# Attention maxima in four groups formed 19 steps later, and PSUM banks shared four for scores and two for side tiles

## The diff under test

Score banks go from three to four and side banks from three to two. The maxima of an image are ordered in four groups of 32 tiles, one for each half of the queries and four heads, instead of two groups of 64, and each group has its own transposed row tile and DMA. They are formed 19 steps later: steps 0 to 18 of a slot make the last 76 tiles of its own image, steps 19 to 31 the first 52 of the next. The prologue therefore makes 52 maximum tiles and one row tile instead of 128 and two, and the last slot, which made none, makes 76. The query operand is stored by halves, and is loaded with 12 transfers for a head group where there were 6; TensorE waits for the constants after the prologue, not before.

```diff
@@ ...
 QUAD = 4
 SLOTS = 4
 STEPS = 32
-SIDES = 3
-RING = 3
+SIDES = 2
+RING = 4
 HEADS = STEPS * 4
 TOKENS_AT = (3, 19)
 BACK_AT = (5, 22)
 WOUT_AT = (6, 23)
 EXP_AT = (28, 12)
 SUM_AT = (30, 14)
-ROWS_AT = (17, 1)
+MAX_AT = 19
+ROWS_AT = (27, 3, 11, 19)
+GROUP = 32
+LOADS = 16 * (2 * len(Q_TERMS) + len(K_TERMS))
 def side_work(k, first, last):
     post = not first
     work = []
     if post:
-        if k == ROWS_AT[1]:
-            work.append(("rows", 1))
         for n in range(4):
             if k == TOKENS_AT[0] + n:
                 work.append(("tokens", 1, n))
@@ ...
-    if not last:
-        if k == ROWS_AT[0]:
-            work.append(("rows", 0))
-        work += [("max", n) for n in range(QUAD * k, QUAD * k + QUAD)]
+    ahead = k >= MAX_AT
+    if not ahead or not last:
+        n = QUAD * ((k - MAX_AT) % STEPS)
+        work += [("max", n + i, int(ahead)) for i in range(QUAD)]
+    for j in range(4):
+        if k == ROWS_AT[j] and (j or not last):
+            work.append(("rows", j))
     return work
+LEAD = QUAD * (STEPS - MAX_AT)
+
+
+def tile_of(n):
+
+    j, rest = divmod(n, GROUP)
+    half, quad = divmod(j, 2)
+    s, rest = divmod(rest, 8)
+    i, h = divmod(rest, 2)
+    return QUAD * quad + s, QUAD * half + i, h
+
+
 TAIL = ([("tokens", 1, n) for n in range(4)] + [("back", 0), ("wout", 0), ("back", 1), ("wout", 1)])
 def phase_attn(nc, K, D, X):
-    SIDE0 = MAX_UNITS + 2
...
@@ ...
-        row_in = [[m.sem(f"row_in{u}{z}") for z in range(2)] for u in range(2)]
+        row_in = [[m.sem(f"row_in{u}{j}") for j in range(4)] for u in range(2)]
...
                 def load(b, u, z):
-                    for side_of, (dst, terms) in enumerate(((qo[u], Q_TERMS), (ko[u], K_TERMS))):
-                        for i, t in enumerate(terms):
-                            sp.dma_start(dst[DH * i:DH * i + DH, QUAD * z:QUAD * z + QUAD, :],
-                                         D["qk"][side_of, t, 64 * z:64 * z + 64, bass.ds(b * N, N)]
+                    heads = slice(QUAD * z, QUAD * z + QUAD)
+                    for i, t in enumerate(Q_TERMS):
+                        for half in range(2):
+                            sp.dma_start(qo[u][DH * i:DH * i + DH, half, heads, :],
+                                         D["qk"][0, t, 64 * z:64 * z + 64, bass.ds(b * N + half * CH, CH)]
                                          .rearrange("(s d) n -> d s n", d=DH)).then_inc(op_in[u][z], 16)
-
-                def rows(b, u, z):
-
-                    sp.wait_ge(row_ready, 2 * b + z + 1)
+                    for i, t in enumerate(K_TERMS):
+                        sp.dma_start(ko[u][DH * i:DH * i + DH, heads, :],
+                                     D["qk"][1, t, 64 * z:64 * z + 64, bass.ds(b * N, N)]
+                                     .rearrange("(s d) n -> d s n", d=DH)).then_inc(op_in[u][z], 16)
+
+                def rows(b, u, j):
+
+                    half, quad = divmod(j, 2)
+                    sp.wait_ge(row_ready, 4 * b + j + 1)
                     for t in range(3):
-                        sp.dma_start(qo[u][KQ + t:KQ + t + 1, QUAD * z:QUAD * z + QUAD, :], mrow[z][:, t, :])\
-                          .then_inc(row_in[u][z], 16)
+                        sp.dma_start(qo[u][KQ + t:KQ + t + 1, half, QUAD * quad:QUAD * quad + QUAD, :],
+                                     mrow[j][:, t, :]).then_inc(row_in[u][j], 16)
                 def values_of(b, u):
                     sp.dma_start(rvt[u][:, :, :], D["u"][:, bass.ds(8 * b, 8), C:C + RVW]).then_inc(rv_in[u], 16)
@@ ...
                 values_of(0, 0)
                 for z in range(2):
                     load(1, 1, z)
-                for z in range(2):
-                    rows(0, 0, z)
+                rows(0, 0, 0)
                 def slot(b, u, last):
                     if not last and not is_first(b):
                         sp.wait_ge(s_ready, HEADS * b)
-                        load(b + 1, 1 - u, 1)
+                        for z in range(2):
+                            load(b + 1, 1 - u, z)
                     if not last:
                         wait_if(sp, pv_done, 32 * b)
                         values_of(b + 1, 1 - u)
                     if not is_first(b):
-                        rows(b, u, 1)
                         if not isinstance(b, int) or b > 1:
                             sp.wait_ge(side_ready, side_at(b - 1, ("back", 1)))
                         search_of(b - 1, 1)
-                        sp.wait_ge(side_ready, side_at(b, ("back", 0), last))
+                    rows(b, u, 1)
+
+
+                    rows(b, u, 2)
+                    search_of(b, 0)
+                    rows(b, u, 3)
                     if not last:
                         rows(b + 1, 1 - u, 0)
-                    search_of(b, 0)
-                    if not isinstance(b, int) or b < B - 2:
-
-                        sp.wait_ge(s_ready, HEADS * b + 96)
-                        load(b + 2, u, 0)
                 over(sp, B, slot)
                 sp.wait_ge(side_ready, side_at(B - 1, ("back", 1), True))
@@ ...
             @block.tensor
             def _(pe):
                 pe.wait_ge(w_in, 16)
-                pe.wait_ge(const_ready, 2)
-
                 def fill(w, b, u, free, bank):
                     wait_if(pe, side_saved, free)
                     kind = w[0]
                     if kind == "max":
-                        s, rest = divmod(w[1], 16)
-                        i, h = divmod(rest, 2)
-                        return pe.matmul(side[bank][:, :], qo[1 - u][0:KQ, s, i * C:(i + 1) * C],
-                                         ko[1 - u][0:KQ, s, h * CH:(h + 1) * CH], start=True, stop=True)
+                        s, i, h = tile_of(w[1])
+                        of_u = 1 - u if w[2] else u
+                        return pe.matmul(side[bank][:, :], qo[of_u][0:KQ, i // QUAD, s, i % QUAD * C:(i % QUAD + 1) * C],
+                                         ko[of_u][0:KQ, s, h * CH:(h + 1) * CH], start=True, stop=True)
                     if kind == "rows":
-                        z = w[1]
-                        pe.wait_ge(row_step, 4 * (2 * (b + 1 - z) + z) + 1)
-                        return pe.matmul(side[bank][0:32, 0:C], negmax[:, 32 * z:32 * z + 32], K["ident"][:, :], start=True, stop=True)
+                        j = w[1]
+                        of = b if j else b + 1
+                        pe.wait_ge(row_step, 4 * (4 * of + j) + 1)
+                        return pe.matmul(side[bank][0:16, 0:C], negmax[:, 16 * j:16 * j + 16], K["ident"][:, :], start=True, stop=True)
                     if kind == "tokens":
                         h, n = w[1], w[2]
@@ ...
                     half, quad = divmod(g, 2)
                     h, n = QUAD * quad + i, 4 * k + i
-                    wait_if(pe, p_ready, HEADS * b + (n - 2 if n >= RING else n - 1 if n < 2 else -2))
-                    if k in (0, 8) and i == 0:
-                        pe.wait_ge(row_in[u][quad], rows_count(b, u))
-                    pe.matmul(S[n % RING][:, :], ko[u][:, h, j * C:(j + 1) * C], qo[u][:, h, half * CH:(half + 1) * CH],
+                    wait_if(pe, p_ready, HEADS * b + n + 1 - RING)
+                    if j == 0 and i == 0:
+                        pe.wait_ge(row_in[u][g], rows_count(b, u))
+                    pe.matmul(S[n % RING][:, :], ko[u][:, h, j * C:(j + 1) * C], qo[u][:, half, h, :],
                               start=True, stop=True).then_inc(s_ready, 1)
                 def values(b, u, k):
@@ ...
                                          start=(j == 0), stop=(j == 6))
                     last.then_inc(den_done, 1)
-                for z in range(2):
-                    pe.wait_ge(op_in[0][z], 192)
-                    for n in range(64 * z, 64 * z + 64):
-                        fill(("max", n), -1, 1, n + z + 1 - SIDES, (n + z) % SIDES).then_inc(side_ready, 1)
-                    fill(("rows", z), z - 1, 1, 65 + 65 * z - SIDES, (64 + 65 * z) % SIDES).then_inc(side_ready, 1)
+                for n in range(LEAD):
+                    if n % GROUP == 0:
+                        pe.wait_ge(op_in[0][n // GROUP], LOADS)
+                    fill(("max", n, 1), -1, 1, n + 1 - SIDES, n % SIDES).then_inc(side_ready, 1)
+                fill(("rows", 0), -1, 1, LEAD + 1 - SIDES, LEAD % SIDES).then_inc(side_ready, 1)
+                pe.wait_ge(const_ready, 2)
                 def slot(b, u, last):
                     first = is_first(b)
@@ ...
                         for n in range(8):
                             score(b, u, n // 4, n % 4)
                     for k in range(STEPS):
-                        if not last and k % 16 == 0:
-                            pe.wait_ge(op_in[1 - u][k // 16], loads(b + 1, 1 - u))
+                        if not last and k in (MAX_AT, MAX_AT + 8):
+                            pe.wait_ge(op_in[1 - u][(k - MAX_AT) // 8], loads(b + 1, 1 - u))
```

(45 more changed lines are left out.)

## What the kernel has to compute

```python
S, R, DH = (8, 2, 16)
b, n, dim = x.shape                      # 16, 1024, 128
scale = DH ** (-0.5)
sq = (x @ wq_s).reshape(b, n, S, DH).transpose(0, 2, 1, 3) * scale
sk = (x @ wk_s).reshape(b, n, S, DH).transpose(0, 2, 1, 3)
rv = (x @ wv_r).reshape(b, n, R, DH).transpose(0, 2, 1, 3)
search_attn = jax.nn.softmax(jnp.einsum('bsid,bsjd->bsij', sq, sk), axis=-1)
retrieved = jnp.einsum('bsij,brjd->bsird', search_attn, rv)
rq = (x @ wq_r).reshape(b, n, S, DH).transpose(0, 2, 1, 3) * scale
rk = retrieved @ wk_ret
retrieval_attn = jax.nn.softmax(jnp.einsum('bsid,bsird->bsir', rq, rk), axis=-1)
out = jnp.einsum('bsir,bsird->bsid', retrieval_attn, retrieved)
return out.transpose(0, 2, 1, 3).reshape(b, n, S * DH) @ w_out
```

## Baseline

| what | before |
|---|---|
| median of 3 runs | 4942.04 us (4937.94 to 4942.81) |
| profiled execution | 4943.43 us, span 4941.8 us |
| first and last score tile start | 1301.0 us, 3273.1 us |
| first and last maximum tile start | 1220.3 us, 3176.3 us |
| a slot's stretch, 1420 to 1543 us: PE, DVE, ACT, POOL busy | 118.84, 91.71, 75.95, 92.46 of 123.00 us |
| same stretch: granted clock, DMA share | 1.00, 0.24 |
| maximum reduce (DVE), exponential (ACT), mean | 683 ns, 600 ns |
| score and maximum matmuls (PE), mean | 388 ns, 398 ns |
| pair sum (POOL), mean | 4532 ns |

### Profiler output for the unedited kernel

How to read it: one execution, slowest core, us unless ns; L and a number is a source line. 1 busy time by engine, 2 the same in 40 slices (tenths; PEclk the granted TensorE clock), 3 DMA queues, 4 the chain that set the end, 5 groups by cost and what they waited for, 6 DMA issues and landing times. The chain is left out here.

```text
span 4941.8 us, 75311 instructions
## 1 busy us (share of the span) xinstructions
PE 4227.2 (86%) x23034; PEld 1655.7 (34%) x23035; DVE 2891.6 (59%) x5461; ACT 2186.0 (44%) x4040; POOL 1827.6 (37%) x1333
## 2 busy tenths in 40 slices
PE   5799999756999999999999999977999999876513
PEld 2343434233222222222222222224444444453312
DVE  4788888666877767676767677523000000256774
ACT  3333333155366656565656566654444444431400
POOL 1100000046277767676767677872000000120401
PEclk9999999978799999999999999988999999966655
DMA  3555556258122222222222222011000000111504
GB/s 137 139 131 124 137 120 137 74 206 236 23 32 32 32 33 33 33 32 33 32 33 32 33 32 32 8 43 46 0 0 0 0 0 0 68 65 40 198 0 149
DMA packets 185054, 313.43 MB, mean 63 GB/s; under 512 B 44279, under 2 KB 103677, under 8 KB 182285
## 3 DMA queue, kind: packets, MB, share of 16 engines
q1 hardware_dynamic: 155400, 270.21, 23.5%
q10 hardware_dynamic: 24960, 28.87, 1.7%
q0 software_dynamic: 4368, 10.07, 0.7%
HBM read 102.88 MB, written 78.12 MB: 37 GB/s over the span
## 5 line engine op out<-in xcount | busy, mean ns | idle before, releaser
L1678 DVE TENSOR_REDUCE at_mx<-at_side 128x1 f32<-128x512 f32 x2048 | 1294.9, 683 | 415.1 <-PE at_side L1581 404.2
L1752 ACT ACTIVATE at_P<-at_S 128x512 f32<-128x512 f32 x2048 | 1120.3, 600 | 750.3 <-PE at_S L1613 700.1
L1511 POOL TENSOR_TENSOR at_pairs<-at_P 128x2048 f32<-128x2048 f32 x256 | 1160.2, 4532 | 317.0 <-ACT at_P L1752 296.5
L1613 PE MATMUL at_S<-at_qo,at_ko 99*128 99x512 bf16 x2048 | 786.1, 388 | 75.1 <-ACT at_P L1752 75.1
L1581 PE MATMUL at_side<-at_ko,at_qo 96*128 96x512 bf16 x2048 | 789.2, 398 | 44.0 <-DMA at_ko<-qk 23.2
L2034 ACT ACTIVATE ff_hs<-ff_ph,ff_b 128x512 f32<-128x512 f32 x512 | 351.7, 687 | 524.2 <-PE ff_ph L2004 524.2
L1624 PE MATMUL at_num<-at_P,at_rvt 128*32 128x512 f32 x4096 | 551.6, 611 | 0.0
L2004 PE MATMUL ff_ph<-ffn_Y,ff_w 128*128 (+1 forms) x1024 | 524.8, 595 | 8.7 <-DMA ff_b<-in_b_dram 8.7
L2018 PE MATMUL ff_po<-ff_hs,ff_w2s 128*128 128x512 f32 x1024 | 522.9, 593 | 0.0
L2053 DVE SCALAR_TENSOR_TENSOR X<-ff_po,ffn_b2w,X 128x512 f32 (+1 forms) x32 | 24.0, 751 | 822.7 <-PE ff_po L2018 822.7
L834 DVE SCALAR_TENSOR_TENSOR la_dwq<-la_pad,la_taps,la_dwq 128x1024 f32<-128x1024 f32 x384 | 491.5, 1280 | 11.1
(11 more groups left out here) (416 smaller groups left out, 4542.6 us busy)
## 6 DMA issues: line engine op xcount, KB each, us to landing
la_rep<-la_pad SPq DMA_DIRECT2D x512, 162.8 KB, 3.6
qk<-ap_part SPq DMA_DIRECT2D x32, 768.0 KB, 3.7
at_qo<-qk SPq DMA_DIRECT2D x192, 128.0 KB, 4.7
at_ko<-qk SPq DMA_DIRECT2D x192, 128.0 KB, 7.6
n_ln_xs<-X SPq DMA_DIRECT2D x96, 256.0 KB, 2.3
u<-ap_us SPq DMA_DIRECT2D x32, 320.0 KB, 4.0
X<-in_x_dram SPq DMA_DIRECT2D x4, 2048.0 KB, 22.7
conv<-conv_Y SPq DMA_DIRECT2D x16, 512.0 KB, 2.6
```

The lines of the kernel that those rows point to most:

```text
L1511: g.tensor_tensor(pairs[i % 2][:, :, :], P[a][:, :, :], P[a + 1][:, :, :], ALU.add).then_inc(pair_done, 1)
L1613: pe.matmul(S[n % RING][:, :], ko[u][:, h, j * C:(j + 1) * C], qo[u][:, h, half * CH:(half + 1) * CH], start=True, stop=True).then_inc(s_r ...
L1678: v.reduce_max(mx[:, n // 2, n % 2:n % 2 + 1], side[bank][:, :], AX.X).then_inc(side_saved, 1)
L1752: a.activation(P[k % SLOTS][:, i, :], S[(4 * k + i) % RING][:, :], ACT.Exp).then_inc(p_ready, 1)
```

## Measured

Run time went up by 0.88%.

The changed kernel takes 4986.43 us (median of 4 runs, 4982.84 to 4988.39) against 4942.43 us before (median of 4 runs, 4937.94 to 4946.82): 44.0 us more, ratio 1.0088, 95% interval 1.0071 to 1.0106. The profiled span is 4985.3 us against 4941.8.

The account below looks back on a forecast made before the run. Bound: TensorE's in-order queue in attention, 16 slots of about 123 us, VectorE's side-bank drains close behind. 120 + 15 - 33 = 102 us lost, less coinciding side waits, about 90: 5032 us, range 4980 to 5070; slower 0.79.

Parts of the forecast that it names:

- a fourth side tile in a burst must wait for the second reduce: Attention steps without a denominator product: with two side banks the fourth maximum tile starts 1.78 us after the first, delaying TensorE 0.47 us.
- The sum of it, 7.5 us a slot: Attention slots: the fourth maximum tile's delay, about 0.47 us in each of sixteen steps, gives 7.5 us a slot lost.
- two more row tiles a slot cost 2 us: Attention slots: two more row tiles each hold a side bank some 1.3 us, with one other left; about 2 us more.
- the fourth score bank returns 1.5 us a slot, at most 2.2: Attention slots: it returns only TensorE's waits for ScalarE, 38.7 us in eight slots, less four waits of about 5.2 us.
- 15 times one slot: Attention stage: a net loss of 8 us a slot, taken over 15 slots, makes 120 us lost.
- The prologue, 33 us saved: Prologue, 80.7 us before: 53 tiles at perhaps 0.8 us take 42 us, loads stand ahead of the first row transfer.
- The last slot, 15 us lost: Last slot: gains 76 tiles in steps which had only few, going from about 100 us to about 115 us.
- The sum on record: Whole kernel: 120 + 15 - 33 = 102 us lost, less side waits that fall together, about 90: 5032 us.
- net 8 us a slot: Attention slots: 7.5 us for side bank waits and 2 for row tiles, less 1.5 from the fourth score bank.

## Afterwards

### Why the prediction had the direction and missed the size

The main cause of the measured outcome is the third side bank, which the change gives away. With two side banks in place of three and nothing else changed the kernel took 5116.12 us, 172 us more than before; with the maxima moved and the banks left three and three it took 4886.62 us, 57 us less. The measured 44 us of loss is the sum of a large loss and two gains, the fourth score bank and the moved maxima. The prediction, 5032 us or 90 us of loss, counted both gains too small, and the loss too; the measured time lies near the low end of its range, 4980 to 5070 us.

A slot is the work on one image, 32 steps; a plain slot holds no turn of the program loop.

The plain slot, from the timelines (us):

| kernel | slot 1 | whole kernel |
|---|---|---|
| before (three side, three score banks) | 121.5 | 4943.8 |
| two side banks, three score banks | 132.0 | 5116.1 |
| two side banks, four score banks | 128.6 | 5062.6 |
| maxima moved, banks three and three | 120.6 | 4886.6 |
| the change (moved, two and four) | 127.5 | 4986.4 |

- **That a fourth side tile in a burst must wait for the second reduce, 0.47 us in each step without a denominator product: right, to within 0.02 us.** Those steps take 3.31 us where they took 2.85, the steps with a denominator product 3.94 as before. Halving the columns of the reduce, and so its time from 683 to 423 ns, brought them back to 2.88 us and the kernel to 4870.02 us. The Trainium skill (VectorE: DVE Perf Modes, "The perf-mode tier table (the rule you actually need)") gives `tensor_reduce` only its basic rate (1x), wherever the data lies. The traces agree with a time set by the columns: 256 columns less save 260 ns, about 1.02 ns a column; all of them read PSUM.
- **The sum of it, 7.5 us a slot: too small.** It is 10.5 us (132.0 less 121.5). The steps with transposes of the sums suffer too, by 0.4 to 0.8 us each, even those with a denominator product: they hold five or more side tiles, and VectorE's copies and reciprocals hold a bank as a reduce does. From 1800 to 2800 us the side tiles' weight loads waited 30.7 us for those reciprocals with the third side bank taken away and nothing else changed, 10.6 before. This error alone would have made the forecast too low.
- **That two more row tiles a slot cost 2 us: wrong, and the largest part of what the forecast had in excess.** The slot with the moved maxima alone is 0.9 us shorter than before. The forecast counted tiles and took the cost of one from the matmul's wait of about 0.5 us (7.3 us over 16); the weight load's wait behind the same row tile was 15.2 us over 16, twice that. Before, a row tile stood first in a step without a denominator product and made it some 1.4 us longer (4.20 to 4.40 us against 2.85). In the new order it is the last tile of its step and costs 0.4 to 0.6 us over two steps: four cost about 2 us where two cost 2.9. VectorE's four operations on it took 0.27 to 0.29 us each in both, so the halved tile did not free VectorE sooner, but no run moved the tile alone. Against the forecast that is 2.9 us a slot, over 15 slots some 44 us.
- **That the fourth score bank returns 1.5 us a slot, at most 2.2: wrong.** It returns 3.4 us (132.0 less 128.6), by four steps a slot which fall from about 4.8 to 3.95 us. In these ScalarE waits for the value product to copy it out, and with three banks the second score matmul waits behind that copy. The bound came from one line of the chain of waits, the score matmuls' waits for ScalarE of 38.7 us, most of it given to the loop's turn. The weight load's wait for the same exponential stood in the same list as 329.3 us, and not all of it was hidden by the product before: in one such step of the kernel before, at 1576.2 us, the load waited 1.24 us and the matmul 0.74.
- **15 times one slot: too coarse.** The loop makes two slots and then turns, and a turn cost 11.0 us over two plain slots before, 7.8 after (262.7 less twice 127.5). With both bank counts and the old order it cost 11.8 and with the moved maxima alone 8.2, so what shortens it came with the moved maxima: their order, their row tiles or their loads, which no run separates. A turn is a pause and a slow stretch behind it. At one turn of the kernel before TensorE stood still for 5.1 us, waiting for ScalarE, which was itself idle for 6.4 us with nothing to wait for that the profile shows, and then ran at a granted clock of 0.50 from 2298.5 to 2309 us, where it had run at 1.00; in the changed kernel it stood 3.3 us and ran at 0.50 from 2295.2 to 2301.3. The change adds 6.0 us to a plain slot, but 67.4 us to slots 1 to 14 together, 4.8 each.
- **The prologue, 33 us saved: a little small.** It is 39.4. The pace of a tile was 0.70 us (52 tiles from 1217.6 to 1253.9 us), not 0.8, and the first row transfer held the first score up by 4.4 us only, though the loads stood ahead of it.
- **The last slot, 15 us lost: right.** It goes from 99.4 to 114.5 us.

So the sum on record, 120 + 15 - 33 less some 12, became 73 + 15 - 39 - 1 - 3 = 45 us (slots before the last, last slot, prologue, the first scores up to the first value product, and the earlier start), against 43.5 in the spans. What failed is the first term: net 8 us a slot was forecast, and 4.9 came. Of its parts the side bank was 3.0 us too small, the row tiles 2.9 too large and the fourth score bank's return 1.9 too small; the rest, from a plain slot's 6.0 to 4.9, is mainly the five turns, each 3.2 us cheaper. That the first two errors nearly cancel is luck and not foresight: with the side bank's true price and nothing else changed the forecast would have been some 45 us farther off.

The Trainium skill (PSUM — Partial Sum Buffer, "Specifications (TRN2)" and "The four PSUM rules") states eight banks a partition, with the output of one matmul within one. Two and four rotating banks, the numerator and the denominator are eight, as three and three were; the kernel could not keep the third side bank beside a fourth score bank. No run here tried more than eight.

### What to carry to other kernels

When two rotations share a fixed number of banks, find for each the longest burst that TensorE issues without other work between, and compare it with the time from a tile's matmul to its drain: a bank pays where the rotation stalls in such bursts, not where its engine has the most idle time. A side product that keeps the draining engine busy for long seems to belong at the end of a burst, ahead of a long product: here two of them at the head of a step cost more than four of half the size at its end. And a change of several parts is worth taking apart, since here the moved maxima alone gave 57 us, and the exchange of banks on top of them took 100 (4986.4 less 4886.6).

### What was not expected of the hardware

- The weight load's wait in the chain of waits can tell more than the matmul's: 329.3 against 38.7 us for the same releaser in eight slots. Most of it lies under the product before, but a step with a ScalarE copy lost 0.9 us of real time to it.
- The parts do not add up between slots and prologue: moving the maxima gave -57.2 us, the banks +118.8, together +61.6, and both at once +44.0. In the plain slot they do add: 121.5 - 0.9 + 7.1 = 127.7 against 127.5. The rest is mainly that the two side banks slow 130 tiles of prologue by 12.3 us and 53 tiles by 2.0, and the turns of the loop, where both at once cost less than the sum of the parts.
- The query operand in twice as many transfers of half the size (64 KB, 3.5 us to landing, where it was 128 KB and 4.7) cost nothing that the slots show: with it and the old banks a plain slot was 0.9 us shorter than before.
- A pause of TensorE at the loop's turn costs more than its length: after 3.3 to 5.1 us of standing still the granted clock in the rows was 0.50 for another 6 to 10 us, and eight value products in a row took 1.94 us there where they took 1.07.
